# A new setup order in a gated cross-attention and ternary FFN kernel

## The edit

K's product goes over wk in four loaded pieces, and its scale is found together with wq's. V's whole projection stands in front of q's. V's split rows are copied into the zeroed `vd` by 25 small DMAs on SyncE's queue, where matmuls with shifted identities and copies out of PSUM did it before. wo's scale comes from row sums of its absolute values (ScalarE, with an accumulator) where it came from the largest absolute value. Scores, the shift by the maxima and the exponential of the first tile of both batches' first half steps stand in front of the barrier, and so does q of the second pair. wo's low half is made by GpSimd behind the first two x halves. The sums of absolute FFN weights start one half step later. In the FFN's last group the token sums stand two accumulations earlier, and the first two tiles are taken out before the final scale.

```diff
-            vd = sb(att, "vd", [P, 2, 2, NJ, 3 * VW], f16)
+            vd_flat = sb(att, "vd", [P, NJ * 3 * 2 * 2 * VW], f16)
+            vd = vd_flat[:].rearrange("p (j t a b c) -> p j t a b c", j=NJ, t=3, a=2, b=2)
...
+                V_PIECES = [(h, r - S * h, min(S * h + S, P * (r // P) + P) - r, r // P, r % P)
+                            for h in range(NH) for r in sorted({S * h, max(S * h, P * ((S * h + S - 1) // P))})]
...
-                        sp.dma_start(wk_r, wk_t.rearrange(blocks, p=P)).then_inc(s_wk, 16)
+                        for k in range(DB):
+                            sp.dma_start(wk_r[:, k], wk_t[k * P:(k + 1) * P]).then_inc(s_wk[k], 16)
+                        sp.dma_start(xs[:, 0], x_v[:, 0]).then_inc(s_x0, 16)
                         sp.dma_start(wq_r, wq_t.rearrange(blocks, p=P)).then_inc(s_wq, 16)
-                        sp.dma_start(xs[:, 0], x_v[:, 0]).then_inc(s_x0, 16)
                         sp.dma_start(wv_r, wv_t.rearrange(blocks, p=P)).then_inc(s_wv, 16)
-                        sp.dma_start(wo_r, wo_t.rearrange(blocks, p=P)).then_inc(s_wo, 16)
+                        sp.dma_start(xs[:, 1], x_v[:, 1]).then_inc(s_x1, 16)
...
+                        sp.wait_ge(vd_zero, 1)
+                        sp.wait_ge(vs_hi, 1)
+                        sp.wait_ge(vs_lo, 1)
+                        for h, r, rows, j, p0 in V_PIECES:
+                            sp.dma_start(vd[p0:p0 + rows, j, h - heads_of(j)[0]].rearrange("p a b c -> p (a b c)"),
+                                         vs[r:r + rows, h].rearrange("p a b c -> p (a b c)")).then_inc(v_rows, 16)
...
-                        spread_top(0, max_q, 1)
-                        spread_top(1, max_k, 1)
                         transpose_x(0, 0, X0_BANKS[0])
                         transpose_x(0, 1, X0_BANKS[1])
+                        top_row(0, max_qk, 2)
                         pe.wait_ge(s_wv, 16)
-                        project_v(0)
+                        project_v(0, at=lambda: spread_top(0))
+                        project_v(1)
                         pe.wait_ge(wq_split, DB)
-                        project_q(0, 0, 0, Q0_BANKS[0])
+                        project_q(0, 0, 0, Q0_BANKS[0], between=lambda: top_row(1, max_v, 1))
+                        spread_top(1)
                         project_q(0, 1, 0, Q0_BANKS[1])
-                        project_v(1)
-                        spread_top(2, max_o, 2)
-                        spread_top(3, max_v, 1)
...
-                        for n, (part, b, half) in enumerate(ROWS):
...
                         scores(0, 0, 0, sc_ps)
+                        project_q(1, 0, 1, Q)
+                        pe.wait_ge(shifted, 1)
+                        scores(0, 1, 0, sc_ps)
+                        pe.wait_ge(vs_lo, 1)
+                        top_row(2, max_o, 2)
+                        pe.wait_ge(q_ready, 3)
+                        project_q(1, 1, 1, Q, between=lambda: spread_top(2))
...
+                        a.activation(wk_r, wo_r, ACT.Abs, accum_out=mx[:, 3:4]).then_inc(max_o, 1)
+                        exp(0, 0)
+                        q_high(1, 0, 1, Q)
+                        act.wait_ge(sc_o, 1)
+                        a.activation(wo_r, wo_r, ACT.Copy, scale=sc[:, 3:4])
...
                         def load_sum(c):
-                            if c == 1:
-                                sp.wait_ge(wo_lo, 1)
...
-                        pool.wait_ge(wo_hi, 1)
-                        g.tensor_tensor(wo[:, 1]..., wo_r..., wo[:, 0]..., ALU.subtract).then_inc(wo_lo, 1)
                         for i in range(NP):
...
+                            if i == 0:
+                                pool.wait_ge(wo_hi, 1)
+                                g.tensor_tensor(wo[:, 1]..., wo_r..., wo[:, 0]..., ALU.subtract).then_inc(wo_lo, 1)
...
# behind the barrier, TensorE
-                        pe.wait_ge(pr_zero, 1)
-                        for i in range(PW + 1):
+                        transpose_p(0, 0)
+                        pe.wait_ge(v_rows, 16 * len(V_PIECES))
+                        weigh_v(0, 0)
+                        for i in range(1, PW + 1):
...
# behind the barrier, ScalarE
-                        a.copy(wo[:, 0], wo_r).then_inc(wo_hi, 1)
-                        for s in range(2):
-                            a.copy(axh[:, s, 0, :], xn[:, s, :]).then_inc(ax_hi, 1)
+                        p_high(0, 0)
+                        for s in range(2):
+                            act.wait_ge(xn_ready, 5 + s)
+                            a.copy(axh[:, s, 0, :], xn[:, s, :]).then_inc(ax_hi, 1)
+                        exp(1, 1)
+                        q_high(1, 1, 1, Q)
+                        scale_x_on_act(AHEAD, 0)
+                        a.copy(wo[:, 0], wo_r).then_inc(wo_hi, 1)
+                        abs_sum(0)
...
# behind the barrier, VectorE
+                        scale_x(2)
+                        p_low(0, 0)
+                        q_low(1, 1, 1, Q)
...
# FFN, last group
-                            if n == 14:
+                            if n == sums_after:
                                 token_sums(g, first)
...
-                    group(NG - 1, (NG - 1) % 2)
+                    group(NG - 1, (NG - 1) % 2, sums_after=12)
...
                             take_out(g, 0)
+                            take_out(g, 1)
                             final_scale(g)
                             finish_in_place(g, 0)
-                            for tt in range(1, GT):
+                            finish_in_place(g, 1)
+                            for tt in range(2, GT):
                                 take_out(g, tt)
                                 finish_in_place(g, tt)
```

More of the change, by code:

```diff
@@ L182, in build @@
             axh = sb(att, "axh", [P, 2, 2, D], f16)
+            vs = sb(att, "vs", [P, NH, 2, 2, VW], f16)
+            pr = sb(att, "pr", [P, 2, NJ * P])
+            mxs = sb(att, "mxs", [P, 2, NH])
             esc = sb(att, "esc", [P, 1])
@@ L193, in build @@
                 "x_in", "xt_product", "xt_hi", "xt_ready", "q_product", "q_hi", "q_ready", "scores_product"))
+            maxd, shifted, expd, v_rows = (sem("a_" + n) for n in ("maxima", "scores_shifted", "exp_done", "v_rows"))
             ax_hi, ax_lo = sem("a_x_hi"), sem("a_x_lo")
@@ L208, in transpose_x, with project_q @@
                 last.then_inc(xt_prod, 1)
-            def project_q(i, half, par, to, turned=False):
+            def project_q(i, half, par, to, turned=False, between=None):
                 if turned:
@@ L217, in project_q @@
                 for t in range(2 * half, 2 * half + 2):
+                    if t % 2 and between is not None:
+                        between()
                     for n, (a, b) in enumerate(QKV_ORDER):
@@ L278, in scale_x_on_act, with shift_scores, exp @@
                                      scale=rs[:, s:s + 1]).then_inc(ax_hi, 1)
+            def shift_scores(tile, s, banks=sc_ps):
+                n = 2 * tile
+                grids = (banks[:, 0:1024].rearrange("p (k n) -> p k n", k=2)[:, :, 0:SIDE * S].rearrange(
+                             "p k (h c) -> p k h c", h=SIDE),
+                         banks[:, 1024:1024 + HPB * S].rearrange("p (h c) -> p h c", h=HPB))
+                tops = (mxs[:, s, 0:LAST].rearrange("p (k h) -> p k h", k=2), mxs[:, s, LAST:NH])
+                shifted_to = (pr[:, s, 0:LAST * S].rearrange("p (k h c) -> p k h c", k=2, h=SIDE),
+                              pr[:, s, LAST * S:HS].rearrange("p (h c) -> p h c", h=HPB))
+                for side in range(2):
+                    nc.vector.wait_ge(sc_prod, n + side + 1)
+                    nc.vector.tensor_reduce(tops[side], grids[side], AX.X, ALU.max).then_inc(maxd, 1)
+                nc.vector.wait_ge(maxd, n + 1)
+                nc.vector.tensor_tensor(shifted_to[0], grids[0], tops[0].unsqueeze(3).broadcast_to([P, 2, SIDE, S]), ALU.subtract)
+                nc.vector.wait_ge(maxd, n + 2)
+                nc.vector.tensor_tensor(shifted_to[1], grids[1], tops[1].unsqueeze(2).broadcast_to([P, HPB, S]),
+                                ALU.subtract).then_inc(shifted, 1)
+            def exp(n, s):
+                nc.scalar.wait_ge(shifted, n + 1)
+                nc.scalar.activation(pr[:, s, 0:HS], pr[:, s, 0:HS], ACT.Exp, scale=esc[:]).then_inc(expd, 1)
             tmp = ExitStack()
@@ L292, in build @@
                 k_ps = psum[:, 0:DB * KS].rearrange("p (t n) -> p t n", t=DB)[:, :, 0:2 * S]
[L293 to L300, removed]
@@ new lines, in build @@
+                THIRD = psum[:, 1024:1536]
+                X0_BANKS, Q0_BANKS, X1_BANKS = (T2, Q), (O, THIRD), (T2, Q)
+                TOPS = ((0, 2, THIRD), (2, 3, T2), (3, 5, T0))
+                s_wq, s_wo, s_wv, s_cx, s_small, s_x0 = (sem(n) for n in (
+                    "wq_loaded", "wo_loaded", "wv_loaded", "ctx_loaded", "small_loaded", "x0_loaded"))
```

(138 more changed lines are left out.)

103 lines of the change are left out of this document (28 added, 75 removed).

## The computation

```python
# x (2, 2048, 512), context (2, 77, 512), 16 heads of 32, FFN width 2048
def xattn(query, kv):
    q, k, v = heads(query @ w_q.T), heads(kv @ w_k.T), heads(kv @ w_v.T)
    attn = softmax(einsum('bqhd,bkhd->bhqk', q, k) * 32 ** -0.5)
    return einsum('bhqk,bkhd->bqhd', attn, v).reshape(B, T, D) @ w_o.T

def ternary(W):                       # W / gamma rounded to -1, 0, 1
    gamma = mean(abs(W)) + 1e-6
    return sign(W / gamma) * minimum(round(abs(W / gamma)), 1)

def ffn(x):
    h = gelu(x @ ternary(W_fc).T)
    return (layernorm(h) * ln_w + ln_b) @ ternary(W_proj).T

x = x + tanh(g_xattn) * xattn(normed(x), context)
x = x + tanh(g_ffn) * ffn(normed(x))
```

## Baseline

| What | Value |
|---|---|
| median of three runs | 795.33 us |
| the profiled execution's own time | 795.77 us |
| its span in the trace | 793.9 us |
| TensorE (matmul) busy | 764.0 us, 96% |
| VectorE busy | 646.9 us, 81% |
| ScalarE busy | 472.8 us, 60% |
| GpSimd busy | 265.0 us, 33% |
| TensorE busy from 30 to 35 us, 35 to 40 us | 3.63 us, 3.55 us |
| granted TensorE clock from 35 to 40, 40 to 45 us | 0.52, 0.50 of full speed |
| one sum of absolute weights on ScalarE (128x2048) | 1.90 us |

### One profiled run, no edit

One profiled execution on the slowest core, in us unless ns is written; L12 is line 12 of the kernel. 1 busy time (PEld: TensorE's weight loads), 2 busy tenths in 40 slices (PEclk: granted clock), 3 DMA queues, 4 the chain that ended last, 5 costly groups with the idle time before them and its releaser, 6 DMA issues.

```text
span 793.9 us, 14966 instructions
## 1 busy us (share of the span) xinstructions
PE 764.0 (96%) x5610; PEld 438.4 (55%) x5610; DVE 646.9 (81%) x1132; ACT 472.8 (60%) x756; POOL 265.0 (33%) x256
## 2 busy tenths in 40 slices
PE   5888999999999999999999999999999999999995
PEld 4566777777777777544444444444444444444442
DVE  7697888789889888679779789699699698876865
ACT  2378886666666667466376466566555654764651
POOL 2342466756867676404004003021040040202000
PEclk9879999999999999999999999999999999999998
DMA  8158865555554444100102102102003002021011
GB/s 308 54 174 235 230 147 131 155 128 133 119 117 109 81 94 95 27 1 20 34 1 54 53 1 74 33 8 79 19 20 86 0 26 79 0 63 44 0 40 67
DMA packets 112496, 62.33 MB, mean 79 GB/s; under 512 B 97600, under 2 KB 98112, under 8 KB 112448
## 3 DMA queue, kind: packets, MB, share of 16 engines
q1 hardware_dynamic: 112448, 61.69, 29.2%
HBM read 29.69 MB, written 8.39 MB: 48 GB/s over the span
## 4 chain that ended last, share of the span: by engine, by line
issue 50%; POOL 7%; DVE 0%; POOLq 0%
POOL xs L1199 6%; DVE t L1385 0%; POOL grs L1208 0%; POOLq L1149 0%; POOLq L1199 0%; DVE t L1409 0%; POOL g_rs L1192 0%; POOL t L1187 0%; POOLq L1210 0%; POOLq L1197 0%; POOL t L1182 0%; DVE gr L1389 0%; POOLq L1207 0%; POOL t L1185 0%; POOLq L623 0%
## 5 line engine op out<-in xcount | busy, mean ns | idle before, releaser
L1235 PE MATMUL psum<-wt,gw 128*128 128x512 f16 x1024 | 236.7, 379 | 0.0
L1303 ACT ACTIVATE gf<-psum 128x512 f32<-128x512 f32 x128 | 75.6, 590 | 180.8 <-PE psum L1224 175.8
L1235 PEld LDWEIGHTS psum<-wt,gw 128*128 128x128 f16 x1024 | 99.5, 98 | 119.5 <-issue 0.8
L1347 DVE SCALAR_TENSOR_TENSOR gw<-gf,wsc,gw 128x512 f16<-128x512 f32 x128 | 103.1, 805 | 50.8 <-ACT gw L1309 50.7
L1224 PE MATMUL psum<-g_xt_odd,wt 128*128 128x512 f16 x512 | 117.7, 379 | 0.0
L1224 PE MATMUL psum<-g_xt,wt 128*128 128x512 f16 x496 | 114.2, 379 | 0.0
L1309 ACT ACTIVATE gw<-gf,wsc 128x512 f16<-128x512 f32 x128 | 92.4, 722 | 4.4
L813 PE MATMUL psum<-wo,ot 128*128 128x512 f16 x384 | 88.3, 379 | 0.0
L1208 POOL TENSOR_TENSOR grs<-ge,neg_half 128x4 f32<-128x4 f32 x8 | 8.1, 1017 | 238.4 <-DVE ge L1381 238.4
L1224 PEld LDWEIGHTS psum<-g_xt_odd,wt 128*128 128x128 f16 x512 | 50.1, 98 | 60.4
L1355 DVE TENSOR_TENSOR s<-s,gf 128x512 f32<-128x512 f32 x112 | 82.9, 740 | 0.0
(11 more groups left out here) (166 smaller groups left out, 1136.2 us busy)
## 6 DMA issues: line engine op xcount, KB each, us to landing
xs<-x SPq DMA_DIRECT2D x16, 512.0 KB, 4.2
wt<-w_ffn SPq DMA_DIRECT2D x8, 1024.0 KB, 5.4
wc<-w_ffn SPq DMA_DIRECT2D x16, 512.0 KB, 4.5
out<-ob SPq DMA_DIRECT2D x28, 256.0 KB, 2.1
wt<-wk_t SPq DMA_DIRECT2D x1, 1024.0 KB, 5.9
wt<-wq_t SPq DMA_DIRECT2D x1, 1024.0 KB, 8.1
wt<-wv_t SPq DMA_DIRECT2D x1, 1024.0 KB, 11.3
wt<-wo_t SPq DMA_DIRECT2D x1, 1024.0 KB, 13.3
```

What stands on the lines that cost most here:

```text
L1235: last = mm(R[tt][:, :], gw[:, a, h, tt * P:(tt + 1) * P], wpr[:, h, :], start=(h == 0 and a == 0), stop=(h == HB - 1 and a == 1))
L1303: a_.activation(gf[:, h % GR], Z[h % NZ][:, :], ACT.Gelu, scale=1.0 / X_SCALE).then_inc(gelu_done, 1)
L1347: v.scalar_tensor_tensor(gw[:, 1, h, :], gf[:, h % GR], wsc[:, h:h + 1], gw[:, 0, h, :], ALU.mult, ALU.subtract).then_inc(gw_ready, 1)
```

## Forecast, written ahead of the run

From the attention loop on TensorE was taken to bound the kernel, so an earlier loop start ends it equally earlier. Sum: 795.3 - 6.0 (loop earlier) + 1.2 (given back) - 3.8 (end) = 786.7 us; range 782.5 to 791 us.

## Measured

The kernel needs nearly the same time, 0.28% more.

The changed kernel takes 797.71 us (median of 14 runs, 795.68 to 800.30) against 795.99 us of the kernel before in its 14 (793.84 to 797.19). The ratio over these runs is 1.0028 (95% interval 1.0016 to 1.0040), 2.2 us the slower way; the medians differ by 1.7 us. 786.7 us and a faster kernel were forecast.

What follows compares the result with a forecast made beforehand.

Steps and rivals of the forecast that it cites:

- 0.44 us of SyncE's queue: Behind V's split in the setup: the assumed cost to SyncE of issuing one small placing DMA, 25 in all.
- the barrier open at 43.5 us: End of the setup: the barrier was to open at about 43.5 us, 2.4 us earlier than before, with SyncE last.
- the 11 forecast: SyncE's queue in front of the barrier: 25 placing DMAs at 0.44 us each were to take 11 us together.
- the end of V's split: In the setup: estimated near 31 us, where it was 39.0 us before.
- its slow case: Placing DMAs near 1 us each, V's split ending at 36 us: barrier near 61 us, time about 800 us; slower: chance 0.06.
- The gain behind the barrier: Barrier to third pair's projection: second half of turned x issued 6.3 us behind the barrier, 3.6 us better; loop 6.0 earlier.
- the prediction allowed 1.2: Attention loop: later sums of absolute weights and VectorE asking for the fourth and eighth give back 0.6 us each, 1.2 us.
- the 3.8 forecast: FFN's end: VectorE's last output trails TensorE's last matmul by about 1.7 us instead of 5.5, 3.8 us gained.

## Afterwards

### Why the prediction was wrong

**The main cause: 25 small DMAs on one queue hold the barrier.** The DMAs that copy V's split rows to their places (the placing DMAs) stand in front of the barrier between the setup and the attention loop. The prediction priced one at 0.44 us of SyncE's queue, the duration of a 1 KB load in the setup of before, and let the barrier open at 43.5 us. These copies of up to 77 partitions within SBUF took 0.62 to 0.97 us each, 19.6 us together for the 11 forecast, and the barrier opened at 50.6 us, where it had opened at 45.9. That SyncE would be what the barrier waits for was right, and so was the start of the issues: the end of V's split was forecast near 31 us and came at 30.2. With eight of the 25 issues moved to ScalarE's queue and nothing else changed, the barrier opened at 45.2 us and the time went from ratio 1.0028 to 0.9956 (0.9939 to 0.9973), 5.7 us less; with 24 of the 25 left out it was 0.9963. The new setup alone costs 5.7 us too (1.0028 over the 0.9957 of the kernel before with only the change at the end of the FFN), so within the 2 us to which these quotients are known the issue time accounts for its cost. The failed step is the size of one issue: 0.44 us in the sum, 0.78 us measured from one start to the next.

The prediction named an issue near 1 us as the way in which the kernel turns slower, but together with a split of V that ends only at 36 us. The split was early, and 0.78 us an issue was enough.

In the two profiled executions the miss can be laid out. The forecast was 8.6 us less, the span is 0.5 us longer: 9.1 us. Of these, 7.1 us stand at the barrier, 1.1 us between the barrier and the first product that waits for a turned x, 0.8 us in the loop and 0.1 us at the end. Of the 7.1 us, 5.4 went away with the second queue. The other 1.7 us the sum left out: ScalarE finishes scaling wo at 45.0 us, so the barrier could not open at 43.5 however cheap an issue was. Two figures of the prediction do not follow from its own terms either: 31 us and 11 us of issues make 42 us, not 43.5, and the barrier at 61 us of its slow case would by its other terms give 804 us, not 800.

The Trainium skill, "DMA: Bandwidth & Descriptors", section "Issuing engines are not separate DMA queues", says that issuing from several engines saves only the sequencer's time to start a DMA, and that this is usually small beside the transfer. The first half agrees with the run on two queues, which gained what the issues had cost. The second does not hold for these DMAs: while SyncE was issuing, the DMA engines moved 16 GB/s and were busy for 0.08 of the time, and it was the issuing that held the barrier.

**The gain behind the barrier was smaller than forecast: 2.5 us to the projection of the third pair, not 3.6.** That projection is the first product that waits for an x turned by DMA. It started 14.7 us behind the barrier, before the change 17.2. The prediction let the second of the pair's two DMA transposes, the second turn, be issued 6.3 us behind the barrier; it was issued at 10.6, since GpSimd takes the next pair's reciprocal deviation in front of the second x half, and VectorE made the statistics for it late. Nor was that issue the right thing to count. With VectorE's statistics moved ahead the turn was issued at 8.3 us, and the projection stayed at 14.7. With the 1.5 MB of loads that stood between the two turns moved behind them as well, the projection started at 10.6. Four kernels with the loads in their old place, the changed one among them, show 14.6 to 14.7 us each, with barriers from 45.2 to 52.2 us: behind the barrier the turned x stood in the line of the loads.

**Even with its queue mended, the new setup gains nothing that can be measured.** With the placing DMAs on two queues the kernel is at 0.9956, with the old setup and the same end of the FFN at 0.9957. The trace with two queues shows where the gain goes: the barrier opens 0.7 us earlier than in the kernel before, the projection of the third pair starts 3.2 us earlier (59.90 for 63.10), but the FFN only 1.2 us (340.67 for 341.90). TensorE, idle for 3.8 us in front of the barrier, has 0.50 of full speed from 45 to 65 us:

```profile
45.00:65.00 20.00, 14.30 (x99) 10.98 (x100) 11.66 (x25) 12.38 (x17) 9.92 (x9) 0.50 0.85 264
```

At that clock the ten transposes of the first P take 2.37 us where they took 1.25, which the wait for the turned x still covers, and the projection takes 5.28 us where it took 4.14, which nothing covers: at the next transposes of P the lead is 2.05 us (68.17 for 70.22). So the slower projection takes 1.1 of the lost 2 us. The other 0.8 us, lost later in the loop, were not separated. The lead that is left is smaller than the intervals.

**The loop.** The changed kernel lagged 2.2 us behind the kernel before at the projection of the third pair and 4.2 us at the start of the FFN: 2 us lost, where the prediction allowed 1.2 because ScalarE's sums of absolute FFN weights come half a step later. The sums are the smaller part of it. VectorE now waits for the fourth and for the eighth sum, where before it waited for neither:

```profile
91.08 0.16 DVE L1013 TENSOR_REDUCE asum<-asum 128x1 f32<-128x4 f32 x1 [0.44 <-ACT wt L920]
127.11 0.16 DVE L1013 TENSOR_REDUCE asum<-asum 128x1 f32<-128x4 f32 x1 [0.44 <-ACT wt L920]
```

But TensorE's lag, from one half step's transposes of P to the next, grows there only from 2.89 to 2.92 us and from 3.47 to 3.73, 0.3 us together. Other parts are the projection of the third pair (4.49 us for 4.14), a wait of 0.35 us for a turned x at 119 us and one of 0.43 us for VectorE at 262 us. Whether the new order causes these stays open: the kernel with only the change at the end of the FFN, whose loop is that of before, also drifts by 0.65 us against it from the transposes of P behind that projection (69.31 for 70.22) to the FFN (341.64 for 341.90).

**The end was right.** It was forecast that the output steps that trail TensorE's last matmul shrink from 5.5 us to 1.7; the trace shows 1.8, and the kernel before with only the change at the end of the FFN gives 0.9957 (0.9933 to 0.9981), 3.4 us for the 3.8 forecast. This gain hides more than half of what the setup costs: by the quotient of the two ratios, the kernel would be 0.7% slower without it.

**The median lies above the trace.** The profiled pair differs by 0.3 us, the medians by 1.7. The same setup up to V's split runs in five kernels whose edits leave its work as it is, and in four of their traces it is slower: V's rows begin to be placed at 31.9 to 33.9 us, where the changed kernel and the one with two queues show 30.3. V's projection in the changed kernel's trace, and then in the trace with both turns of x ahead of the loads:

```profile
17.18 6.23 PE L442 MATMUL psum<-wt,cx 128*77 128x512 f32 x14
```

```profile
18.86 8.25 PE L442 MATMUL psum<-wt,cx 128*77 128x512 f32 x14
```

The granted clock from 15 to 20 and from 20 to 25 us was 1.00 and 1.00 in the first, 0.61 and 0.71 in the second, whose first placing DMA is issued at 33.8 us. Just before that projection TensorE idles for 2.2 us in both, waiting for the largest value of wq. Over the whole span, the five fastest of the changed kernel's 14 executions had a granted clock of 0.986 to 0.987, and five of the six slowest 0.979 to 0.980 (the slowest of all 0.985). A setup that falls to the lower clock in some executions fits this and the spread of 795.7 to 800.3 us; only one execution of the changed kernel has a trace, so for its own longer executions this is argued, not shown.

### What to carry to other kernels

Price a DMA issue by one of the same kind, and multiply it by the count. Here the queue issued one DMA after the other, and the barrier waited for the last issue although TensorE first needed the data 2.6 us behind it. Where many small copies can't be merged, split them over two queues that are idle then; here that took back the 5.7 us, and no more: the kernel then stood where it stands with the old setup. Ask also what ends next, once the wait is gone: at the barrier it was ScalarE's scaling of wo, done at 45.0 us, where the last issue ended at 49.9. Behind the barrier look for loads that are issued ahead of a small transfer for which an engine waits, and for the work that an engine must still do once that transfer has landed, before a gain is booked.

### What the hardware showed that was not expected

Placing DMAs within SBUF of 0.3 to 20 KB cost the issuing queue 0.62 to 0.97 us each, 0.78 from start to start, where the first four loads of the kernel before, of 0.3 to 1 MB, cost it 0.45 to 0.51 us and the ones behind them up to 2.60. The number of rows hardly counted: copies of 2 and 3 rows took 0.64 and 0.65 us, copies of 77 rows 0.77 to 0.97. Issued from two queues at once they cost the same on SyncE, 0.79 us from start to start, and 0.80 us at the median on ScalarE. Which property of these copies makes the issue longer was not tried.

With two queues TensorE idled for 3.8 us in front of the barrier, and its granted clock was 0.50 from 45 to 65 us, the lower of the two levels, though it was busy for 14.3 of these 20 us. In the kernel before it was 0.50 to 0.52 from 35 to 45 us and 1.00 from 50 to 60 us.
